# A two-layer relational graph network and a graph attention layer: the sort by source moved into layer 1's gathers, its plan between the halves of table 2, four store buffers, and attention scalars four blocks at a time

## The chip, the cores and the metric

The kernel runs on one core of one Trainium2 chip. The metric is the device time of one execution in microseconds. A core has five engines with an instruction stream each: TensorE (PE), VectorE (DVE), ScalarE (ACT), GpSimd (POOL) and SyncE (SP), which only issues transfers here. They meet through semaphores. "Gathers" are indirect transfers that POOL issues, 128 rows each.

## The reference

There are N = 6250 nodes with 64 features and 206250 directed edges (src, dst, type), of 65 types. Two layers of a relational network come first, then one layer of attention with 8 heads over the same edges; each of the two parts is added to its input and normed.

```python
def _rgcn_layer(x, src, dst, edge_type, W, Wl):          # called twice
    xw = jnp.einsum('nd,rdh->rnh', x, W)
    msg = xw[edge_type, src]
    key = dst * r + edge_type
    cnt = segment_sum(ones, key)
    norm = 1.0 / maximum(cnt[key], 1.0)
    agg = segment_sum(msg * norm[:, None], dst)
    return relu(agg + x @ Wl)
# x = layernorm(x + rgcn(rgcn(x)))
def _gat_forward(atom_features, edges, W, a, merge_kernel):
    h = einsum('nf,hfu->nhu', atom_features, W)
    scores = leaky_relu(alpha_src[src] + alpha_dst[dst], 0.2)   # 8 scalars a node: h . a
    att = exp(clip(scores, -2, 2))
    out = segment_sum(h[dst] * (att / segment_sum(att, src)[src]), src)
    return leaky_relu(out.reshape(N, -1) @ merge_kernel, 0.2)
# x = layernorm(x + gat(x))
```

## The kernel before

Nodes are handled in NB = 49 blocks of 128. Edges are kept as 1664 columns of 128 (CB), padded so that a column belongs to one block.

**Layer 1.** PE multiplies every block of x by all 66 matrices (65 types and the self matrix): 12 products of 352 columns, in two half-blocks of six (`multiply_half`). ACT copies each from one of four PSUM banks into a store buffer (`empty_half`, L394), two buffers in all, and SP stores a full buffer into `message_table` in DRAM (`store_table`, L368). A half-block can be copied only when its buffer's last store has landed (`half_row_stored`). Meanwhile DVE sorts the edges by destination: a merge network of minimum and maximum instructions over 1664 columns (`exchange` L969 and L970, `mirrored` L976 and L977, `facing` L982 and L983, `merge` L1010). From stage 8 on, the sort works in two column groups (of 8 and of 5 blocks) and alternates between columns and rows, so PE has to transpose the blocks (`turn_blocks`) and ACT has to copy them back (`take_blocks`), 46 times. In PE's and ACT's order these turns stand between half-blocks of the table, one turn and one half-block in turn.

Then come the gathers. A half is 8 columns of edges; there are 208 halves for each layer. For each half ACT copies 8 index columns (`load_indices`, L503), POOL issues a tick instruction (L511) and 8 gathers from the table (L513), DVE makes 8 weighted one-hot matrices (`weighted_onehots`, L535), and PE adds the messages into PSUM (`sum_messages`, L525). Two sets of 8 slots are in flight; `used` tells that PE has finished a half.

**Layer 2** does the same from the hidden rows `hs`: table 2, then gathers. While table 2 is built, DVE sorts the edges again, this time by source. The order is written out by hand in each engine:

```python
empty(act, 1, hs, 0, BEFORE2)                  # BEFORE2 = 10 half-blocks
for m in range(WEIGHTS):                       # 46 turns
    take_blocks(act, m, 1)
    empty(act, 1, hs, BEFORE2 + m, BEFORE2 + m + 1)
```

After the sort, first nodes go to DRAM and come back to all partitions; DVE makes masks from them (L1233, L1239). Then the **plan** is made, with the table's products all issued: in four parts, PE multiplies masks by ones (L799) and picks source numbers with one-hot choices (L805), which DVE makes from the result (L1248 to L1261). ACT copies two results (L698, L699), and only behind these stand layer 2's index copies.

**Between layer 2 and attention** DVE adds the sums to `hs` (L1206), applies the ReLU (L1207), adds x, and norms (`normed`, L1278 to L1286), while POOL clears the 128 x 25480 arena (L1399). Then for each of the 49 blocks ACT copies the rows, PE transposes them (L822), ACT copies that back, PE multiplies by 16 columns (L826) and DVE takes two times 8 scalars. `node_rows` (features, 1, 8 scalars) and `source_parts` are stored; POOL waits for both.

**Attention.** POOL gathers 1632 columns of `node_rows` (L1413) through a ring of 64 slots, SP counting the landed ones (L630) after it has issued 20 loads of residual rows (L622). PE, ACT and DVE make scores, exponentials and weighted sums in batches of 8 columns (among them L1333).

Of the kernel before, what the change touches and what calls it, by code (L numbers as in the profile page):

```python
# [121 lines left out]
def gnn_program(nc, x, src, dst, typ, W1, Wl1, W2, Wl2, W, a, merge, consts, out):  # L122
    with ExitStack() as ctx:
# [49 lines left out]
        asrc = ring[:, 3200:3200 + NB * H].rearrange("p (b h) -> p b h", h=H)  # L173
        asrcb = ring[:, 3600:3600 + NB * HP // 2].bitcast(BF16).rearrange("p (b h) -> p b h", h=HP)
        ohw = ohr.rearrange("p u e -> p (u e)")

# [40 lines left out]
        stage = [carve(TH * TC) for _ in range(2)]  # L217
# [10 lines left out]
        ends, edges, back = x2w[:, 1024:1024 + 4 * NH], x2w[0:NH, 0:4 * P], x2w[0:NH, 4 * P:6 * P]  # L228
        first_key, last_key = element[0:1, :], ohw[0:1, 0:CB]
# [73 lines left out]
        alpha_rows_in = sem("alpha_rows_in")  # L303
# [50 lines left out]
        half_row_stored = [sem(f"half_row_stored{c}") for c in range(2)]  # L354
# [3 lines left out]

        def store_table(sp, l):
            tv = table.rearrange("(b p r) f -> b p (r f)", p=P, r=R)  # L360
            @passes(sp, NB)
            def _(b):
                for h in range(2):
                    w = TH * TC - (D if h else 0)

                    k = h * TH + TH - 1
                    wait(sp, bank_emptied[k % TB], b * (2 * TH // TB) + (emptied(k, l) + 1))
                    sp.dma_start(tv[bass.ds(b, 1), :, h * TH * TC:h * TH * TC + w].rearrange("b p c -> (b p) c"),  # L368
                                 stage[h][:, 0:w]).then_inc(half_row_stored[h], 16)

        def wait_table(eng, l):
            for h in range(2):
                eng.wait_ge(half_row_stored[h], 16 * NB * (l + 1))
# [10 lines left out]
        def empty_half(act, l, rows, b, buf, h, ahead):  # L384
# [3 lines left out]
            wait(act, half_row_stored[h], b * 16 + l * 16 * NB)  # L388
            for c in range(TH):
# [4 lines left out]
                ins = nc.scalar.copy(stage[h][:, c * TC:c * TC + w], bank(k % TB, w))  # L394
# [37 lines left out]
        BEFORE2 = 10  # L432
# [33 lines left out]

        def turn_blocks(pe, m, l=0):

            pe.wait_ge(rows_sorted, m + 1 + l * (WEIGHTS + 2))
            blocks = sources(m)  # L470
            for j, chunk in enumerate(chunks(m % 2)):
                n = chunks_by(m) + j + l * chunks_by(WEIGHTS + 2)
                wait(pe, blocks_back, n - 2)
                for k in range(len(chunk)):
                    ins = pe.transpose(bank(5 + n % 3)[:, k * P:k * P + P], blocks[4 * j + k], ident)  # L475
                ins.then_inc(blocks_turned, 1)

        def take_blocks(act, m, l=0):

            for j, chunk in enumerate(chunks(m % 2)):  # L480
                n = chunks_by(m) + j + l * chunks_by(WEIGHTS + 2)
                act.wait_ge(blocks_turned, n + 1)
                w = len(chunk) * P
                nc.scalar.copy(landing(m, l)[:, chunk[0] * P:chunk[0] * P + w], bank(5 + n % 3, w)).then_inc(blocks_back, 1)  # L484


# [9 lines left out]

        def load_indices(act, l):
            @passes(act, NJ)
            def _(i):
                for h in range(2):  # L500

                    wait(act, used[h], i + l * NJ)
                    nc.scalar.copy(idxr[:, h * HALF:(h + 1) * HALF], idx1[:, bass.ds(i * U + h * HALF, HALF)]).then_inc(ready[h], 1)  # L503
# [12 lines left out]

        def sum_messages(pe, l):
            @passes(pe, NJ)
            def _(i):
                for h in range(2):  # L520
                    wait(pe, weighed[h], i + (l * NJ + 1))
                    at = tile_values(pe, binrow, i, h, NB - 1)
                    for k in range(h * HALF, (h + 1) * HALF):
                        wait(pe, slot[k], i * 16 + 16 * (GATHERED[l] + 1))
                        ins = pe.matmul(ps[:, bass.ds(at[k - h * HALF] * D, D)], ohr[:, k, :], payr[:, k, 0:D],  # L525
                                        start=False, stop=False, skip_group_check=True)
                    ins.then_inc(used[h], 1)

        def weighted_onehots(dve, l):
            @passes(dve, NJ)  # L530
            def _(i):
                for h in range(2):
                    wait(dve, used[h], i + l * NJ)
                    for k in range(h * HALF, (h + 1) * HALF):
                        ins = nc.vector.tensor_scalar(ohr[:, k, :], iota, lo_f[:, bass.ds(i * U + k, 1)],  # L535
                                                      norm[:, bass.ds(i * U + k, 1)], ALU.is_equal, ALU.mult)
                    ins.then_inc(weighed[h], 1)
# [31 lines left out]
        def summed(k, u):  # L569
            return bank(4 + k % 2 * 2 + u // 4)[:, u % 4 * P:u % 4 * P + ZW]  # L570

# [3 lines left out]
        def _(sp):  # L575
# [34 lines left out]
            sp.wait_ge(alpha_copied, NB)  # L610
# [34 lines left out]

        @block.scalar
        def _(act):
            act.wait_ge(pads_written, 1)
            for t, d in ((src_i, src), (typ_i, typ)):
                act.dma_start(t[:, 0:FULL], d[0:FULL * P].rearrange("(p c) -> p c", c=FULL)).then_inc(edges_loaded, 16)  # L650
                act.dma_start(t[0:REST, FULL:FULL + 1], d[FULL * P:E].rearrange("(p c) -> p c", c=1)).then_inc(edges_loaded, 16)
            act.dma_start(element, consts[:, C_I:C_END]).then_inc(edges_loaded, 16)
            act.wait_ge(x_loaded, 32)
            take_rows(act, 0, xs, 0)
            take_turned(act, 0, 0, 0)

            empty(act, 0, xs, 0, BEFORE)
            for m in range(WEIGHTS):
                take_blocks(act, m)
                empty(act, 0, xs, BEFORE + m, BEFORE + m + 1)  # L660
# [800 lines left out]
```

## Time and profile before

| | |
|---|---|
| time, median of 3 runs | 7959.62 us (7951.25 to 7959.99) |
| the profiled execution's own time | 7962.49 us |
| its span | 7960.7 us, 89287 instructions |
| busy: PE, DVE, ACT, POOL | 4493.7, 3310.7, 1064.8, 4981.6 us |
| mean DMA rate | 50 GB/s |

The span runs from the first to the last instruction. Busy is the time in which an engine had an instruction at work; waiting on semaphores is not in it. The idle time of an instruction is put down in brackets to what released it. "issue" there means that nothing in the profile was waited for. PE's products in 32-bit floats show as two records each.

### The profile page before, as it was taken

Reading aid. Unit: us, or ns where it says so; the run is one execution under the profiler, and the core shown is the slowest. Engines: PE = TensorE matmul, PEld = TensorE weight load, DVE = VectorE, ACT = ScalarE, POOL = GpSimd, SP = SyncE. Lnnn points to the kernel's source line nnn. Section 1 sums busy time; section 2 is a strip of 40 time slices with the busy share of each in tenths; the row PEclk is TensorE's granted clock in tenths of the full one; section 3 lists DMA queues with packets and bytes.
Section 4 is the critical chain, followed back from the end, with each engine's and each line's share of the span. In section 5 each row is a group of like instructions: output and inputs, shape, how many; then the busy total and the mean of one; then the engine's idle time right before and its main releaser. Section 6 shows DMA issues by size and latency. Waiting matters only on the chain. (4 is left out here: it accounts for less than half of the span.)

```text
span 7960.7 us, 89287 instructions
## 1 busy us (share of the span) xinstructions
PE 4493.7 (56%) x18634; PEld 3387.9 (43%) x18635; DVE 3310.7 (42%) x10454; ACT 1064.8 (13%) x2734; POOL 4981.6 (63%) x5585
## 2 busy tenths in 40 slices
PE   5756555555555565755555555554455555555555
PEld 3434333333333333443333333333455555555555
DVE  8892222222222289222222222223455555555555
ACT  4531000000000043500000000000111111111112
POOL 0005777777777600077777777775577777777772
PEclk8766555555555576955555555555555555555556
DMA  6333111111111232511111111112411111111112
GB/s 214 150 129 118 26 26 26 26 26 26 26 26 26 38 161 113 240 26 26 26 26 26 26 26 26 26 26 14 40 29 28 29 28 29 28 29 29 29 29 18
DMA packets 242267, 401.49 MB, mean 50 GB/s; under 512 B 134664, under 2 KB 136278, under 8 KB 216924
## 3 DMA queue, kind: packets, MB, share of 16 engines
q0 software_dynamic: 158720, 170.37, 11.8%
q1 hardware_dynamic: 82344, 225.26, 8.1%
q10 hardware_dynamic: 948, 3.44, 0.1%
q14 instruction: 215, 1.76, 0.1%
q8 instruction: 40, 0.66, 0.0%
HBM read 186.22 MB, written 212.51 MB: 50 GB/s over the span
## 5 line engine op out<-in xcount | busy, mean ns | idle before, releaser
L513 POOL DMA_INDIRECT ring<-message_table,idxr x3328 | 3162.4, 950 | 950.4 <-issue 780.5
L525 PE MATMUL ps<-ring,ohr 128*128 128x64 f32 x6656 | 2265.3, 445 | 1958.6 <-DMA ring<-message_table,idxr 1943.2
L525 PEld LDWEIGHTS ps<-ring,ohr 128*128 128x128 f32 x6656 | 1664.3, 311 | 2559.5 <-issue 2557.7
L535 DVE TENSOR_SCALAR ohr<-cst,arena 128x128 f32<-128x128 f32 x3328 | 892.2, 350 | 3271.1 <-PE ps L525 3271.0
L1413 POOL DMA_INDIRECT ring<-node_rows,wbuf x1632 | 1661.4, 1018 | 466.1 <-issue 391.2
L847 PE MATMUL ps<-ring,ohr 128*128 x4032 | 925.0, 421 | 93.8 <-DVE ohr L1333 93.8
L847 PEld LDWEIGHTS ps<-ring,ohr 128*128 128x128 f32 x4032 | 878.8, 330 | 162.9 <-issue 162.9
L511 POOL TENSOR_TENSOR tick<-tick 1x1 f32<-1x1 f32 x416 | 76.8, 185 | 1285.6 <-DMA message_table<-arena 652.6
L838 PE MATMUL ps<-identb,wbuf 128*16 128x128 bf16 x2016 | 257.2, 309 | 876.7 <-DVE wbuf L1325 876.7
L419 PE MATMUL ps<-wbuf,xrT 64*128 64x352 f32 x2352 | 667.2, 613 | 40.3 <-ACT arena L394 39.2
L1361 DVE TENSOR_TENSOR arena<-arena,ps 128x65 f32 x2016 | 449.2, 223 | 496.7 <-issue 240.4
L503 ACT COPY idxr<-arena 128x8 int32 (+1 forms) x416 | 82.0, 198 | 4091.5 <-PE ps L525 4091.5
L838 PEld LDWEIGHTS ps<-identb,wbuf 128*16 128x16 bf16 x2016 | 186.9, 125 | 901.5 <-DVE wbuf L1325 825.6
L394 ACT COPY arena<-ps 128x352 f32<-128x352 f32 (+1 forms) x1176 | 450.8, 460 | 280.1 <-PE ps L419 203.2
L419 PEld LDWEIGHTS ps<-wbuf,xrT 64*128 64x128 f32 x2352 | 357.8, 231 | 247.2 <-ACT arena L394 113.2
L722 ACT COPY rowplan<-ps 16x1024 bf16<-16x1024 bf16 x252 | 252.4, 1002 | 1369.2 <-PE ps L838 1369.2
L969 DVE TENSOR_TENSOR arena<-arena 128x512 f32<-128x512 f32 (+2 forms) x546 | 341.5, 625 | 40.0 <-ACT arena L484 13.9
L1348 DVE TENSOR_TENSOR wbuf<-wbuf,ring 128x8 f32<-128x8 f32 x2016 | 272.5, 170 | 158.2 <-SPq L630 103.8
L970 DVE TENSOR_TENSOR arena<-arena 128x512 f32<-128x512 f32 (+2 forms) x546 | 337.1, 617 | 0.0
L1333 DVE TENSOR_TENSOR ohr<-wbuf 128x1024 f32<-128x1024 bf16 x252 | 307.1, 1219 | 0.8 <-DVE arena L1361 0.6
L475 PE MATMUL ps<-cst,arena 128*128 128x128 f32 x611 | 132.4, 381 | 251.3 <-DVEq L1081 251.1
L475 PEld LDWEIGHTS ps<-cst,arena 128*128 128x128 f32 x611 | 100.3, 195 | 321.2 <-DVEq L1081 310.0
(217 smaller groups left out, 1694.7 us busy)
## 6 DMA issues: line engine op xcount, KB each, us to landing
message_table<-arena SPq DMA_DIRECT2D x98, 1056.0 KB, 3.9
message_table<-arena SPq DMA_DIRECT2D x98, 1024.0 KB, 3.9
ring<-message_table,idxr POOLq DMA_INDIRECT x3328, 2.4
ring<-node_rows,wbuf POOLq DMA_INDIRECT x1632, 2.4
wbuf<-in_L_gnn_W SPq DMA_DIRECT2D x4, 1040.0 KB, 9.8
node_rows<-x2w SPq DMA_DIRECT2D x1, 1788.5 KB, 22.3
arena<-in_dst SPq DMA_DIRECT2D x2, 805.5 KB
x2w<-node_rows SPq DMA_DIRECT2D x16, 96.0 KB
```

Source lines behind the costliest of these rows:

```text
L394: ins = nc.scalar.copy(stage[h][:, c * TC:c * TC + w], bank(k % TB, w))
L419: pe.matmul(bank(k % TB, TC), xrT[q, buf, :], wbuf[q, k * TC:k * TC + TC], start=True, stop=True).then_inc(table_product, 1)
L513: nc.gpsimd.indirect_dma_start(payr[:, k, 0:D], None, table, bass.IndirectOffsetOnAxis(ap=idxr[:, k:k + 1], axis=0),).then_inc(slot[k], 16)
L525: ins = pe.matmul(ps[:, bass.ds(at[k - h * HALF] * D, D)], ohr[:, k, :], payr[:, k, 0:D], start=False, stop=False, skip_group_check=True)
L535: ins = nc.vector.tensor_scalar(ohr[:, k, :], iota, lo_f[:, bass.ds(i * U + k, 1)], norm[:, bass.ds(i * U + k, 1)], ALU.is_equal, ALU.mult)
L838: ins = pe.transpose(bank(u % 2, 512, WIN).bitcast(BF16)[:, j * P:j * P + P], oh[:, u % 4, j, :], identb[:, :])
L847: ins = pe.matmul(summed(u, j), woh[:, u % 2, j, :, :].rearrange("p n h -> p (n h)"), ring[:, bass.ds(slots[j], ZW)], start=True, stop=True)
L969: both(V.tensor_tensor(yv[:, :, 0, :], xv[:, :, 0, :], xv[:, :, 1, :], ALU.min), V.tensor_tensor(yv[:, :, 1, :], xv[:, :, 0, :], xv[:, :, ...
L970: V.tensor_tensor(yv[:, :, 1, :], xv[:, :, 0, :], xv[:, :, 1, :], ALU.max))
L1333: V.tensor_tensor(woh[:, g % 2, :, :, :], oh[:, g, :, :, None].to_broadcast([P, GB, WIN, H]), att[:, g, :, None, :].to_broadcast([P, GB, W ...
L1361: ins = V.tensor_tensor(z, z, summed((u - 3) % 4, j), ALU.add)
L1413: nc.gpsimd.indirect_dma_start(ring[:, t % RB * RW:t % RB * RW + RW], None, node_rows, bass.IndirectOffsetOnAxis(ap=dst_of[:, t:t + 1], ax ...
```

## The change

1. The sort by source becomes a generator, `by_sources`, that yields the columns done after each step. In layer 1's gathers DVE makes a half's one-hot matrices and then takes steps of the sort until 3000 columns are done or blocks have to be turned, from half 6 on. PE's and ACT's turns stand in the order of the halves, one turn ahead of that half's sums, through one PSUM bank (7) instead of three.
2. The order of table 2 has no turns left. The plan stands in PE's order between half-blocks 16 and 32, two half-blocks at a time between its steps.
3. Table 2 has four store buffers: two more lie in `x2w` and in the one-hot space `ohw`. DVE waits for all stores before it clears the sums of layer 2.
4. The last ReLU is folded into the addition of x.
5. The attention scalars go through in 13 groups of four blocks: PE transposes straight from `x2`, ACT copies 512 columns, PE makes four products, DVE takes two copies. POOL no longer waits for the store of `source_parts`.

The core of the diff (ACT's and PE's other lines are moved in the file and otherwise as they were):

```diff
-        stage = [carve(TH * TC) for _ in range(2)]
+        stages = [carve(TH * TC) for _ in range(2)] + [x2w[:, 0:TH * TC], ohw[:, 0:TH * TC - D]]
...
-        half_row_stored = [sem(f"half_row_stored{c}") for c in range(2)]
+        half_row_stored = [sem(f"half_row_stored{c}") for c in range(4)]
...
-            wait(act, half_row_stored[h], b * 16 + l * 16 * NB)
+            q = (2 * b + h) % (4 if l else 2)
+            wait(act, half_row_stored[q], 16 * (b if l == 0 else stores(0, q) + (2 * b + h) // 4))
...
-        BEFORE2 = 10
+        SORT_FROM = 6
+        SHARE = 3000
+        PLAN = 16
...
+        def turned(n, l):
+            return bank(7 if l else 5 + n % 3)
...
+            def by_sources():
+                dve.wait_ge(edges2_loaded, 64)
+                node_bits(dst_i)
+                yield 3 * CB
...
+                yield from sort_words()
...
+            layer_start(0)
+            work = by_sources()
+            for j in range(2 * NJ):
+                weigh_half(dve, 0, j // 2, j % 2)
+                share = SHARE if j >= SORT_FROM else 0
+                while share > 0:
+                    columns = next(work, None)
+                    if columns == TURN:
+                        turned_in.append(j)
+                    share = share - columns if columns else 0
+            layer_end(0)
+            V.tensor_scalar(hs, hs, 0.0, None, ALU.max).then_inc(layer1_out, 1)
...
+            wait_table(dve, 1)
+            layer_start(1)
+            weighted_onehots(dve, 1)
+            layer_end(1)
...
-            link(V.tensor_tensor(xs, xs, hs, ALU.add))
+            link(V.scalar_tensor_tensor(xs, hs, 0.0, xs, ALU.max, ALU.add))
...
+            for g, blocks in enumerate(GA):
+                n = len(blocks)
+                z = bank(6 + g % 2, n * 2 * H).rearrange("p (b h) -> p b h", h=2 * H)
+                dve.wait_ge(alpha_product, g + 1)
+                V.tensor_copy(x2[:, blocks[0]:blocks[0] + n, D + 1:RW], z[:, :, H:2 * H])
+                V.tensor_copy(asrc[:, blocks[0]:blocks[0] + n, :], z[:, :, 0:H]).then_inc(alpha_copied, 1)
```

In ACT's order:

```diff
+            for j in range(2 * NJ):
+                load_half(act, 0, j // 2, j % 2)
+                for m, at in enumerate(turned_in):
+                    if at == j - 1:
+                        take_blocks(act, m, 1)
```

In PE's order:

```diff
+            for j in range(2 * NJ):
+                for m, at in enumerate(turned_in):
+                    if at == j:
+                        turn_blocks(pe, m, 1)
+                sum_half(pe, 0, j // 2, j % 2)
...
+            multiply(pe, 1, 0, PLAN)
+            pe.wait_ge(step_masks_ready, 1)
+            pe.wait_ge(source_parts_ready, 2)
...
+                ins.then_inc(steps_summed, 1)
+                multiply(pe, 1, PLAN + 4 * c, PLAN + 4 * c + 2)
+                for h in holding(c):
...
+                multiply(pe, 1, PLAN + 4 * c + 2, PLAN + 4 * c + 4)
...
+            multiply(pe, 1, PLAN + 16, 2 * NB)
```

In POOL's order:

```diff
-            pool.wait_ge(parts_stored, 16)
```

## Rows read from the trace of the kernel before

**Rows 1.** Stage windows: start:end, length, busy PE, PEld, DVE, ACT, POOL, clock, DMA share, GB/s.
```profile
653.00:2763.00 2110.00, 1133.06 (x3339) 832.79 (x3338) 449.76 (x1669) 40.68 (x206) 1618.50 (x1872) 0.50 0.15 28
2763.00:3332.00 569.00, 398.37 (x1524) 233.59 (x1524) 414.16 (x721) 289.06 (x824) 0.00 (x0) 0.76 0.44 183
5634.00:7812.00 2178.00, 1254.32 (x8022) 1130.35 (x8022) 1268.77 (x5237) 317.74 (x503) 1707.63 (x1821) 0.50 0.17 29
```

**Rows 2.** Timeline in layer 1's gathers: start, length, engine, line, operation.
```profile
670.17 1.96 PE L525 MATMUL ps<-ring,ohr 128*128 128x64 f32 x8 [0.46 <-DMA ring<-message_table,idxr]
...
697.31 0.96 POOL L513 DMA_INDIRECT ring<-message_table,idxr  x1 [0.15 <-issue]
...
698.57 0.94 POOL L513 DMA_INDIRECT ring<-message_table,idxr  x1 [0.30 <-issue]
...
699.42 0.20 ACT L503 COPY idxr<-arena 128x8 int32 x1 [9.94 <-PE ps L525]
...
707.02 0.18 POOL L511 TENSOR_TENSOR tick<-tick 1x1 f32<-1x1 f32 x1
```

**Rows 3.** Timeline where layer 2's gathers begin.
```profile
3376.28 0.95 POOL L511 TENSOR_TENSOR tick<-tick 1x1 f32<-1x1 f32 x1 [625.66 <-ACT idxr L503]
```

**Rows 4.** Groups of DVE's instructions from 2776 to 3216: busy us, mean ns, idle before.
```profile
L969 DVE TENSOR_TENSOR arena<-arena 128x512 f32<-128x512 f32 (+2 forms) x273 | 170.7, 625 | 19.9 <-ACT arena L484 6.9 <-DVE arena L970 3.4 <-DVE arena L1010 0.9
...
L1233 DVE TENSOR_SCALAR_CACHE_REDUCE arena<-arena,cst 128x1664 f32<-128x1664 f32 x4 | 7.8, 1946 | 5.5 <-DMA arena<-first_nodes 5.4
...
L977 DVE TENSOR_TENSOR arena<-arena 128x832 f32<-128x832 f32 x7 | 7.1, 1018 | 0.0
```

**Rows 5.** Timeline of DVE in the sort.
```profile
2897.42 0.69 DVE L969 TENSOR_TENSOR arena<-arena 128x512 f32<-128x512 f32 x1
...
2898.74 0.69 DVE L969 TENSOR_TENSOR arena<-arena 128x512 f32<-128x512 f32 x1
```

**Rows 6.** Timeline in the attention stage.
```profile
5672.28 1.22 DVE L1333 TENSOR_TENSOR ohr<-wbuf 128x1024 f32<-128x1024 bf16 x1
5672.32 2.00 POOL L1413 DMA_INDIRECT ring<-node_rows,wbuf  x1 [0.31 <-issue]
```

**Rows 7.** Timeline of ACT, table 2: its start, and after the sort.
```profile
2768.47 0.30 ACT L378 COPY xr<-xh 128x128 f32<-128x128 f32 x1 [31.19 <-DVE xh L1207]
...
2771.63 1.29 ACT L394 COPY arena<-ps 128x352 f32<-128x352 f32 x3 [1.77 <-PE ps L419]
...
3302.89 2.18 ACT L394 COPY arena<-ps 128x352 f32<-128x352 f32 x6 [1.14 <-DMA message_table<-arena]
...
3305.70 2.23 ACT L394 COPY arena<-ps 128x352 f32<-128x352 f32 x6 [0.33 <-PE ps L419]
...
3309.24 2.18 ACT L394 COPY arena<-ps 128x352 f32<-128x352 f32 x6 [1.13 <-DMA message_table<-arena]
```

**Rows 8.** Window of table 2 after the sort, columns as in the stage windows.
```profile
3296.00:3322.00 26.00, 21.93 (x101) 14.69 (x100) 0.00 (x0) 19.55 (x60) 0.00 (x0) 1.00 0.81 334
```

**Rows 9.** Timeline between layer 2's sums and the attention stage.
```profile
5487.88 21.33 POOL L1399 MEMSET arena<- 128x25480 f32 x1 [12.22 <-issue]
5491.34 19.52 DVE L1207 TENSOR_SCALAR xh<-xh 128x3136 f32<-128x3136 f32 x1
...
5517.81 0.19 DVE L1279 TENSOR_SCALAR stat<-stat 128x49 f32<-128x49 f32 x1
...
5533.25 0.45 PE L822 MATMUL ps<-cst,xr 128*128 128x128 f32 x1 [45.48 <-ACT xr L709]
...
5604.24 0.38 SPq L611 DMA_DIRECT2D node_rows<-x2w  x1
```

**Rows 10.** Groups of the plan's matrix products on PE.
```profile
L805 PE MATMUL ps<-arena 128*128 128x504 bf16 x50 | 18.2, 541 | 13.9 <-DVE arena L1257 13.9
...
L799 PE MATMUL ps<-arena,onesb 128*128 128x504 bf16 x16 | 4.9, 439 | 2.3 <-DVE arena L1261 2.3
```

**Rows 11.** Timeline of POOL early in the attention stage.
```profile
5658.95 0.18 POOL L1411 TENSOR_TENSOR tick<-tick 1x1 f32<-1x1 f32 x1 [5.01 <-SPq L630]
```

More of the change, by code:

```diff
@@ L368, in _ @@
                     sp.dma_start(tv[bass.ds(b, 1), :, h * TH * TC:h * TH * TC + w].rearrange("b p c -> (b p) c"),
-                                 stage[h][:, 0:w]).then_inc(half_row_stored[h], 16)
+                                 stages[h][:, 0:w]).then_inc(half_row_stored[h], 16)
         def wait_table(eng, l):
-            for h in range(2):
-                eng.wait_ge(half_row_stored[h], 16 * NB * (l + 1))
+            for q in range(4):
+                wait(eng, half_row_stored[q], 16 * stores(l, q))
         def take_rows(act, l, rows, b):
@@ L393, in empty_half @@
                 w = TC - (D if last else 0)
-                ins = nc.scalar.copy(stage[h][:, c * TC:c * TC + w], bank(k % TB, w))
+                ins = nc.scalar.copy(stages[q][:, c * TC:c * TC + w], bank(k % TB, w))
                 if last:
@@ L495, in row_values, with load_half @@
                 skip_runtime_bounds_check_because="the chip counts at most NB - 1 bins before any tile")[1]
+        def load_half(act, l, i, h):
+            wait(act, used[h], i + l * NJ)
+            nc.scalar.copy(idxr[:, h * HALF:(h + 1) * HALF], idx1[:, bass.ds(i * U + h * HALF, HALF)]).then_inc(ready[h], 1)
         def load_indices(act, l):
@@ L500, in _ @@
                 for h in range(2):
[L502 to L503 removed]
+                    load_half(act, l, i, h)
         def gather_rows(pool, l):
@@ L515, in _, with sum_half @@
                         ).then_inc(slot[k], 16)
+        def sum_half(pe, l, i, h):
+            wait(pe, weighed[h], i + (l * NJ + 1))
+            at = tile_values(pe, binrow, i, h, NB - 1)
+            for k in range(h * HALF, (h + 1) * HALF):
+                wait(pe, slot[k], i * 16 + 16 * (GATHERED[l] + 1))
+                ins = pe.matmul(ps[:, bass.ds(at[k - h * HALF] * D, D)], ohr[:, k, :], payr[:, k, 0:D],
+                                start=False, stop=False, skip_group_check=True)
+            ins.then_inc(used[h], 1)
         def sum_messages(pe, l):
@@ L520, in _, with weigh_half @@
                 for h in range(2):
[L521 to L527, printed above, removed]
+                    sum_half(pe, l, i, h)
+        def weigh_half(dve, l, i, h):
+            wait(dve, used[h], i + l * NJ)
+            for k in range(h * HALF, (h + 1) * HALF):
+                ins = nc.vector.tensor_scalar(ohr[:, k, :], iota, lo_f[:, bass.ds(i * U + k, 1)],
+                                              norm[:, bass.ds(i * U + k, 1)], ALU.is_equal, ALU.mult)
+            ins.then_inc(weighed[h], 1)
         def weighted_onehots(dve, l):
@@ L532, in _ @@
                 for h in range(2):
[L533 to L537, printed above, removed]
+                    weigh_half(dve, l, i, h)
         def bin_sizes(pe):
@@ L570, in summed @@
             return bank(4 + k % 2 * 2 + u // 4)[:, u % 4 * P:u % 4 * P + ZW]
+        GA = [range(g, min(g + 4, NB)) for g in range(0, NB, 4)]
+        NA = len(GA)
+        alphaT = [ohw[0:D, 512 * k:512 * k + 512] for k in range(2)]
         NJG = [4 if g == NG - 1 else 8 for g in range(NG)]
@@ L1110, in sort_words @@
                             signal()
-            sort_words()
+                            yield TURN
+            for _ in sort_words():
+                pass
             r3 = lambda t: t.rearrange("p (h c) -> p h c", c=P)
@@ new lines, in _ @@
+            layer_start(0)
[8 more added lines that the diff above has]
+                    share = share - columns if columns else 0
+            assert next(work, None) is None and len(turned_in) == WEIGHTS and turned_in[-1] < 2 * NJ - 8
```

516 lines of the change are left out of this document (258 added, 258 removed).

## The prediction

> **What bounds the kernel now.** I read the page's 40 slices first: two long flat stretches with POOL at 7 tenths and DVE at 2, a third with everything half busy, and a short dense stretch ahead of each of the first two. Cutting the span at the stage borders gives [rows 1]: in layer 1's gathers (2110 us) POOL is busy 1618 us and DVE 450; in the stretch where table 2 is built (569 us) POOL does nothing, and PE, DVE and ACT are each busy only 289 to 414 us; the attention stage is 2178 us. The timeline inside the gathers shows why POOL sets their pace [rows 2]: a gather takes 0.94 us of POOL and the next starts 1.26 us after it, the idle time put down to "issue". ACT's index copy for a later half comes 7.6 us before POOL's tick. So PE, ACT and DVE may each be some 7 us late in a half without POOL noticing, and 208 halves of about 10.05 us make the stage.
>
> Between the two gather stages POOL waits 625.66 us [rows 3]. What ends that wait is a chain of two things: DVE's sort by source, to which the half-blocks of table 2 are tied (46 turns of sorted blocks stand in PE's order, one ahead of each half-block), and then the plan, for which PE has already finished the table.
>
> **Part 1: the sort moves under layer 1's gathers.** By the list of groups, the seven groups of compares sum to 399 us, from L969's 170.7 to L977's 7.1 [rows 4]. In the new place DVE does up to 3000 columns after each half's weights, from half 6 on. Counted by the loop's own rule (a share ends once it passes 3000 columns, or at a turn), that takes halves 6 to 127 of 208, the last turn at 122: 122 halves, 3.3 us of compares each. A full share is three steps of 1.32 us [rows 5], and two shares hold merges as well, some 8 us. Behind about 2 us of weights, that leaves DVE half idle. PE gets at most one turn a half, ahead of its sums: eight transposes at 0.45 us [rows 9] and ACT's copies, some 4.5 us. A backlog of eight sums then takes 4 us (four took 1.96 [rows 2]). That is under 10, and ACT's turn copies stand behind its index copy, so I cost PE, ACT and DVE at nothing; POOL's 7 us of slack covers them. Without it 46 turns would cost up to 207 us.
>
> What is not free is POOL against DVE. In the attention stage L1333, a DVE TENSOR_TENSOR with both inputs in SBUF, starts at 5672.28 and takes 1.22 us; the gather that starts at 5672.32 takes 2.00 us instead of 0.94 [rows 6]. It ends 0.82 us after L1333 does, as if it had stood until then. The compares also have both inputs in SBUF, and last 0.69 or 1.0 us. No row shows gathers beside a sort. The lower bound is nothing, if only that one form blocks; the upper all 399 us of compares. I take the mechanism of the row. A gather makes its request early, and the next one follows 1.24 us after a grant. At random, 399/1226 of the 976 gathers would meet a compare with half of 0.62 us left: 99 us. But a pair of 512-wide compares comes every 1.32 us, so after a first wait of about 0.3 us the next requests fall about 0.1 us ahead of an end: near 0.55 us a half, 60 us in 108 halves. The 14 halves of 832-wide compares cost about 1 us each, and ten 1664-wide instructions 0.6 us each. Together **80 us**, nearer to the row than to either bound.
> The Trainium skill, "SBUF — State Buffer", section "Who interferes with whom", says that a DVE instruction with two SBUF inputs contends with a GpSimd instruction that reads SBUF. The trace agrees for L1333 (2.00 us). The same section reports a probe in which tensor_tensor did not stall a DMA; by that sentence the 80 would be 0.
>
> **Part 2: table 2 without the sort, with four store buffers.** Before, ACT's first copy of rows is at 2768.47 [rows 7] and POOL's tick at 3376.28 [rows 3]: 608 us. Where the sort was over, a pair of half-blocks took 6.35 us (3302.89 to 3309.24), 3.17 each; in it ACT stood 1.13 us for a store ("DMA message_table<-arena") and 0.33 for PE [rows 7]. Four buffers let a store land two half-blocks later, so that wait goes; PE or the DMA engines are late next. ACT's own work, 2.18 + 2.23 us for twelve copies and some 0.3 for three small ones beside them, gives 2.35 a half-block as the lower bound; 3.17 is the upper. The DMA share there is 0.81 at 334 GB/s [rows 8], so 3.17 us move 1.06 MB and a full queue (412) would need 2.6 us. I take 2.75: the 2.6, and some waits for PE left. 98 x 2.75 = 270 us. The plan now stands in PE's order between half-blocks 16 and 32; its matmuls, 18.2 + 4.9 us [rows 10], I add whole, since PE is nearly full there. DVE's work between them lies under the two half-blocks placed for it. DVE's masks need some 13 us after the first nodes are spread (7.8 of it L1233 [rows 4]), against 44 us for 16 half-blocks: hidden. 3.2 us pass before the first copy (2768.47 to 2771.63 [rows 7]) and about 5 after the last, for ACT's two plan copies and the index copies beside the last store. Sum 270 + 23 + 8 = 301, gain **307 us** (266 at 3.17, 347 at 2.35). DVE's new wait for all stores has only its own clearing of the sums and the first weights behind it, some 5 us, and POOL has two halves of slots (20 us) free then: nothing.
>
> **Part 3: between layer 2's sums and attention.** The ReLU L1207 took 19.52 us, while POOL cleared the arena for 21.33 us [rows 9]. It is folded into the addition that followed. L1279, a small instruction of the same kind, then comes at about 5498, and probably stands for POOL until 5509.2 instead; it started at 5517.81, so the gain is **9 us** (5 if even the memset ahead of it stands, 20 if nothing does). The attention scalars took from 5533.25 to 5604.24 [rows 9], 71 us: 49 rounds in which PE, ACT and DVE wait for each other. Now there are 13 groups: four transposes (0.45 + 3 x 0.25) and four matmuls of two records at 0.25 [rows 2] are 3.2 us of PE, and the copies run beside them: 12.25 x 3.2 + 2 = 41 us, gain **30 us** (18 if nothing overlaps on PE, 45 if the transposes hide). That POOL no longer waits for the parts' store I cost at nothing: it starts some 7 us earlier, but after 16 gathers it stands for SP's count of tiles until 5658.95 [rows 11], and SP issues the same loads ahead of that in both kernels.
>
> **Sum.** 307 + 9 + 30 - 80 = 266 us. Against the profiled execution's own 7962.5 (span 7960.7, and 1.8 around it) that gives 7696.5; the median of the three runs is 2.9 lower, within the 9 us by which they differ. I say **7696 us**. 0.2% (16 us) is about what can be told from no change.
>
> **Rivals.**
> *The compares block nothing*, gathers keep their pace: 7616. For it: L1333 reads a bf16 input, repeated, and no long plain compare stands beside a gather. Against: its 2.00 us. 15%.
> *POOL stands for both compares of a step*: about 200 us in place of 80: 7816. For it: two of 0.69 us fit into 1.32 [rows 5], so the second starts before the first has ended, and may let nothing in between. 12%.
> *POOL stands for the whole share* (the other side): nothing gets in between DVE's compares as long as one follows another. Price 399 us, with parts 2 and 3 as above: 8015, slower by 53. It decides from 2.8 us a half in 122 halves. Against: L1333 let POOL in at its end. 5%.
> *The stores set table 2's pace*: 3.17 us remain: 7738. For it: the DMA share of 0.81; against: that leaves a fifth free. 15%.
> The Trainium skill, "SBUF — State Buffer", section "A bandwidth-pool intuition that's wrong", puts a core's HBM path at about 358 GB/s; by it a half-block would take 2.97 us and the time be 7718 (an estimate from that page). The 334 GB/s, with waits in it, neither show nor exclude that.
>
> **How the numbers follow.** The forecast has the remaining 53%, with a range of its own from 7650 to 7750. The range leaves out the two costly lock cases (17%) and takes in the others: 7600 to 7790. Faster by over 0.2%: 0.93; within 0.2%: 0.02; slower: 0.05.
>
> **What would show it.** POOL's mean gather in halves 6 to 127 near 1.02 us, and 0.94 after; layer 1's stage near 2190 us. Table 2's stretch near 300 us, no DMA wait ahead of ACT's copies, POOL's tick near 3376 + 80 - 307 = 3149. Scalars in about 41 us. The prediction is wrong if gathers of 2 us come in rows, if ACT's copies still stand behind stores, or if index copies come late because PE stands in a turn.

## The result, and the profile after

The changed kernel takes 7666.07 us (median of four runs, 7658.15 to 7668.84) against 7957.52 us on the same chip (7951.25 to 7959.99): a ratio of 0.9633, 95% interval 0.9617 to 0.9650. The forecast was 7696 us, with a range from 7600 to 7790. The profiled execution of after is the fastest of its four (7658.15, span 7656.2), so the two profiles lie 304.5 us apart, the medians 291.

The first two stages of [rows 1], cut at the new borders (columns as there):

```profile
649.00:2829.00 2180.00, 1175.42 (x3635) 876.31 (x3635) 834.06 (x2370) 87.17 (x298) 1688.12 (x1871) 0.50 0.16 28
2829.00:3114.00 285.00, 271.17 (x1295) 166.32 (x1295) 48.72 (x73) 239.82 (x739) 0.18 (x1) 0.97 0.90 370
```

Layer 1's gathers are 70 us longer, with DVE at 834 us in place of 450; the stretch of table 2 is half as long, and in it PE is busy 271 of 285 us, the DMA share 0.90 in place of 0.44.

The 70 us are longer gathers. Here are the groups of layer 1's 1664 gathers, before and after (busy us, mean ns, idle us before them):

```profile
L513 POOL DMA_INDIRECT ring<-message_table,idxr x1664 | 1580.5, 950 | 475.4 <-issue 391.4 <-ACT idxr L503 60.0
L538 POOL DMA_INDIRECT ring<-message_table,idxr x1664 | 1650.2, 992 | 475.4 <-issue 398.3 <-ACT idxr L522 52.7
```

Their busy time grew by 69.7 us and POOL's idle time ahead of them not at all, so nothing else made POOL wait. Why a gather becomes longer stands in the timeline of POOL and DVE in half 7, the first with 832-wide compares:

```profile
732.17 0.98 POOL L538 DMA_INDIRECT ring<-message_table,idxr  x1 [0.30 <-issue]
732.50 1.02 DVE L779 TENSOR_TENSOR arena<-arena 128x832 f32<-128x832 f32 x1
733.44 1.02 DVE L780 TENSOR_TENSOR arena<-arena 128x832 f32<-128x832 f32 x1
733.45 1.82 POOL L538 DMA_INDIRECT ring<-message_table,idxr  x1 [0.30 <-issue]
```

The gather at 732.17 has a compare beside it from 0.33 us behind its start on, and takes 0.98 us. The one at 733.45 starts with L780, takes 1.82 us and ends at 735.27, 0.81 us after L780's end at 734.46; beside L1333 it was 0.82 [rows 6].

Table 2, in ACT's timeline (the lines that answer to [rows 7]), POOL's tick [rows 3], and a window with the queues:

```profile
2846.92 2.23 ACT L408 COPY ohr<-ps 128x352 f32<-128x352 f32 x6
...
2849.32 1.20 ACT L408 COPY arena<-ps 128x352 f32<-128x352 f32 x3
2850.83 1.16 ACT L408 COPY arena<-ps 128x352 f32<-128x352 f32 x3 [0.31 <-PE ps L433]
...
2852.02 2.23 ACT L408 COPY arena<-ps 128x352 f32<-128x352 f32 x6
```
```profile
3113.51 0.18 POOL L536 TENSOR_TENSOR tick<-tick 1x1 f32<-1x1 f32 x1 [297.53 <-DMA message_table<-arena]
```
```profile
3080.00:3106.00 26.00, 26.00 (x131) 17.22 (x128) 0.00 (x0) 24.75 (x78) 0.00 (x0) 1.00 1.01 419
```

A pair of half-blocks takes 5.10 us (2846.92 to 2852.02), 2.55 each; no DMA wait stands ahead of a copy, here or anywhere in this table, only 0.31 us of PE. Late in the stretch PE is busy 26.0 of 26 us and the queues are full too (share 1.01, 419 GB/s, against 0.81 and 334 in [rows 8]). From ACT's first copy of rows, now at 2834.13, to POOL's tick it is 279.4 us against 608.

Between layer 2's sums and the attention stage, the lines that answer to [rows 9] and [rows 11]. The first line is of the kernel before: the norm's last product, to which L1126 answers after:

```profile
5529.40 3.42 DVE L1286 TENSOR_TENSOR x2w<-xh,stat 128x3136 f32<-128x3136 f32 x1
```
```profile
5220.40 21.33 POOL L1474 MEMSET arena<- 128x25480 f32 x1 [12.88 <-issue]
5223.85 3.42 DVE L1128 SCALAR_TENSOR_TENSOR xh<-xh 128x3136 f32<-128x3136 f32 x1
5227.37 3.37 DVE L1118 TENSOR_REDUCE stat<-xh 128x49 f32<-128x3136 f32 x1
...
5230.77 11.01 DVE L1119 TENSOR_SCALAR stat<-stat 128x49 f32<-128x49 f32 x1
...
5253.18 3.42 DVE L1126 TENSOR_TENSOR x2w<-xh,stat 128x3136 f32<-128x3136 f32 x1
...
5256.75 1.89 PE L1403 MATMUL ps<-cst,x2w 128*64 128x128 f32 x8 [36.46 <-DVE x2w L1126]
```
```profile
5291.43 0.38 SPq L646 DMA_DIRECT2D node_rows<-x2w  x1
5293.82 11.05 SPq L648 DMA_DIRECT2D source_parts<-ohr  x1
5322.53 0.34 SPq L650 DMA_DIRECT2D xh<-source_parts  x1
5322.91 22.90 SPq L657 DMA_DIRECT2D x2w<-node_rows  x16
```
```profile
5348.73 0.18 POOL L1485 TENSOR_TENSOR tick<-tick 1x1 f32<-1x1 f32 x1 [12.58 <-SPq L665]
```

L1119 stands 11.01 us, to the end of POOL's memset at 5241.73, while the 3136-wide addition and reduction ahead of it ran beside that memset. From the memset's start to the norm's last product it is 32.8 us (5220.40 to 5253.18), 41.5 before. The scalars take 34.7 us (5256.75 to 5291.43; 71.0 before). POOL then stands 12.58 us behind its sixteenth gather, while SP issues its loads: 57.3 us from the store of node_rows to that tick, 54.7 before.

| Stage | predicted, us | measured, us |
|---|---|---|
| layer 1's gathers | 80 lost | 70 lost |
| table 2's stretch | 307 won | 328 won |
| ReLU folded | 9 won | 8.7 won |
| attention scalars | 30 won | 36.3 won |
| attention's start | 0 | 2.6 lost |

Layer 1 also began 4.3 us earlier (648.77 against 653.09), ahead of anything that was changed; it starts between 644 and 656 us in the runs below. Together these are 305 us, against 304.5 between the profiles. Two parts that the table leaves out nearly cancel: layer 2's gathers are 4.7 us shorter, and the attention stage behind POOL's third tick is 5.7 longer. No run here explains them.

### The profile page after: what moved, and what is told of

Read it like the earlier page. It is cut to its first block and busy times, and to the rows that moved or that the text cites. A ratio compares the mean times of both kernels' runs of the same rounds, so it can differ in the third digit from the quotient of the medians.

```text
span 7656.2 us, 84930 instructions
## 1 busy us (share of the span) xinstructions
PE 4365.1 (57%) x18634; PEld 3350.5 (44%) x18635; DVE 3276.9 (43%) x10381; ACT 1039.3 (14%) x2649; POOL 5051.4 (66%) x5585
## 5 line engine op out<-in xcount | busy, mean ns | idle before, releaser
L538 POOL DMA_INDIRECT ring<-message_table,idxr x3328 | 3227.4, 970 | 950.6 <-issue 788.5
L547 PE MATMUL ps<-ring,ohr 128*128 128x64 f32 x6656 | 2237.1, 444 | 1952.0 <-DMA ring<-message_table,idxr 1927.7
L522 ACT COPY idxr<-arena 128x8 int32<-128x8 int32 (+1 forms) x416 | 82.0, 198 | 4039.5 <-PE ps L547 4039.5
L433 PE MATMUL ps<-wbuf,xrT 64*128 64x352 f32 x2352 | 582.0, 558 | 16.4 <-ACT arena L408 15.3
L433 PEld LDWEIGHTS ps<-wbuf,xrT 64*128 64x128 f32 x2352 | 332.6, 209 | 191.6 <-ACT arena L408 70.2
L408 ACT COPY arena<-ps 128x352 f32<-128x352 f32 x888 | 340.1, 469 | 176.7 <-PE ps L433 141.6
L495 PE MATMUL ps<-cst,arena 128*128 128x128 f32 x611 | 152.3, 403 | 145.5 <-DVEq L887 114.3
```

Of the source, the lines that this page charges most:

```text
L408: ins = nc.scalar.copy(stages[q][:, c * TC:c * TC + w], bank(k % TB, w))
L433: pe.matmul(bank(k % TB, TC), xrT[q, buf, :], wbuf[q, k * TC:k * TC + TC], start=True, stop=True).then_inc(table_product, 1)
L538: nc.gpsimd.indirect_dma_start(payr[:, k, 0:D], None, table, bass.IndirectOffsetOnAxis(ap=idxr[:, k:k + 1], axis=0),).then_inc(slot[k], 16)
```

## The experiments

The theory is the prediction's: the time moved in these parts and for these reasons. The rivals stand with each run. Each run has its ratio to the kernel before on the same chip. A difference to the changed kernel is the difference of its ratio and 0.9633, times 7957.5 us. In the code, `pass_no` is 0 in the sort by destination and 1 in the sort by source.

**Which instructions hold gathers.** One-input copies of the same shapes in place of the compares:

```diff
+                if pass_no[0]:
+                    both(*(V.tensor_reduce(yv[:, :, s, :], xv[:, :, s, :, None], AX.X, ALU.max) for s in range(2)))
+                    return
...
```

> In the sort by source each pair of compares becomes two copies of the same shapes, written as reductions over an axis of one, so that an instruction of the same length reads one SBUF input in place of two; the turns, the transposes and the shares stay. The edges are thus not sorted (the first nodes of the tiles are replaced by evenly spaced ones, so that the plan stays well formed), the output isn't the reference's and attention is not read; only layer 1's gathers are. Theory (a gather stands while VectorE runs a compare with two SBUF inputs): the stage from the first tick to the first instruction of the next table falls from 2180 us to about 2112, the gathers' mean of layer 1 from 1.00 to 0.945 us. Rival (the 70 us are the load of the shares: VectorE late with the weights, PE's and ACT's turns, the semaphores): 2170 to 2185 as in the changed kernel.

The timeline beside the first copies:

```profile
735.81 0.98 POOL L538 DMA_INDIRECT ring<-message_table,idxr  x1 [0.30 <-issue]
736.14 3.92 DVE L785 TENSOR_REDUCE arena<-arena 128x832 f32<-128x832 f32 x4
737.10 0.95 POOL L538 DMA_INDIRECT ring<-message_table,idxr  x1 [0.30 <-issue]
738.35 0.95 POOL L538 DMA_INDIRECT ring<-message_table,idxr  x1 [0.30 <-issue]
739.60 0.95 POOL L538 DMA_INDIRECT ring<-message_table,idxr  x1 [0.30 <-issue]
```

Four copies of 832 columns in 3.92 us, and no gather is held. The stage, from the first tick to DVE's addition of the sums, is 2127.1 us: 53 of the 70 us are gone, with the same turns and the same time on DVE. The expected 2112 left out that the 1664-wide instructions are still there which pack each edge into one word to be sorted and take its fields out again. The table below shows it: POOL's ticks, in us behind the first tick of layer 1 in each kernel's own timeline.

| half | before | after | one input | cut in two | timed | no pause |
|---|---|---|---|---|---|---|
| 6 | 63.99 | 67.78 | 67.78 | 67.65 | 67.62 | 67.33 |
| 24 | 245.23 | 274.18 | 250.78 | 270.71 | 254.30 | 267.35 |
| 120 | 1211.69 | 1274.63 | 1220.00 | 1282.35 | 1226.48 | 1297.88 |
| 127 | 1282.17 | 1351.88 | 1297.13 | 1359.42 | 1297.39 | 1373.85 |
| 207 | 2087.50 | 2157.18 | 2103.83 | 2165.76 | 2109.64 | 2196.34 |

With one input the kernel is behind by 3.8 us at half 6 and 5.6 at half 24 (the words), and loses 6.6 more from half 120 to 127 (the fields); after has the same steps, 3.8 at half 6 and 6.8 for the fields.

The fields also limit what this run shows. A reduction with one input holds no gather, but some of the fields' instructions with one input do. In the changed kernel:

```profile
1960.39 1.03 DVE L1038 TENSOR_SCALAR arena<-arena 128x1664 f32<-128x1664 int32 x1
1960.78 1.45 POOL L538 DMA_INDIRECT ring<-message_table,idxr  x1 [0.30 <-issue]
```

L1038 reads one tensor and ends at 1961.42; the gather ends 0.81 us after that. It goes through 1664 columns in 1.03 us, where a reduction takes 0.98 for 832.

**Every compare twice.**

```diff
+                for t in range(1 + pass_no[0]):
+                    both(*(V.tensor_tensor(o, a, b, op) if scale is None else V.scalar_tensor_tensor(o, a, scale, b, ALU.mult, op)
+                           for o, op in ((lo, ALU.min), (hi, ALU.max))))
...
```

> Each pair of compares of the sort by source is run twice with the same inputs and outputs; nothing else changes. Theory (the cost is gathers standing behind compares): the layer 1 stage grows by as much again as it did, 70 us (55 to 85), total about 7736 us. Rival (the cost comes from the turns and semaphores, whose number stays): 0 to 10 us, total 7666 to 7676. Rival (the shares now make VectorE late with the weights): over 120 us, with PE waiting for the weights.

7763.91 us, ratio 0.9748 (0.9733 to 0.9763): 92 us more. The stage grew by 92 us too. The mean gather of both layers went from 970 to 992 ns over 3328 (73 us) and POOL's tick, itself a small instruction of POOL, from 183 to 228 ns over 416 (19 us). So the compares cost, with the number of turns as it was; the size lies above the 55 to 85 us expected.

**Every compare cut in two.**

```diff
+                n = 2 if pass_no[0] else 1
+                ins = [V.tensor_tensor(o, i, j, op) if scale is None else V.scalar_tensor_tensor(o, i, scale, j, ALU.mult, op)
+                       for out, op in ((lo, ALU.min), (hi, ALU.max))
+                       for o, i, j in zip(*(parts(t, n) for t in (out, a, b)))]
+                both(ins[0], ins[-1])
...
```

> Each compare of the sort by source is cut into two instructions of half the size. In the changed kernel's trace a gather stands only where a compare is running 0.13 to 0.30 us after the gather's recorded start, and then until that one compare ends; so the price is the rest of one compare, and a shorter compare costs less. Theory: the 832-wide pairs cost 0.75 us each and become 416-wide, the 512-wide of 0.68 us become about 0.41; of the 70 us about 40 stay, total about 7636 (7625 to 7650). Rival (the cost goes by the time that VectorE spends in compares, which grows by some 0.14 us for each instruction added): total 7666 to 7690.

7677.19 us, ratio 0.9641 (0.9628 to 0.9654): no gain, as the rival said. The table shows 3.5 us won up to half 24, where 832 became 416, and more than that lost behind it. The gathers beside the first pieces:

```profile
728.88 1.96 POOL L538 DMA_INDIRECT ring<-message_table,idxr  x1 [0.30 <-issue]
731.14 1.32 POOL L538 DMA_INDIRECT ring<-message_table,idxr  x1 [0.30 <-issue]
```
```profile
727.93 4.22 DVE L778 TENSOR_TENSOR arena<-arena 128x416 f32<-128x416 f32 x8
```

Eight pieces of 0.53 us follow one another without a gap. The gather at 728.88 ended at 730.84; by the 0.81 it was let in at 730.03, 1.15 us after its start, and so stood for more than one piece. What I had assumed, that a gather waits only for the rest of the one instruction that is running, doesn't always hold in such a row: of the 182 gathers that a piece held in halves 6 to 127, 28 stood past its end. In the changed kernel too, 11 of 223 stood to the end of the pair's second compare.

**Compares timed behind a gather's start.** What is left of the theory is where a compare stands against a gather. DVE waits for a landed gather, runs a small one-input reduction as a pause, then the compare (`beat` stands ahead of each):

```diff
-        SHARE = 3000
+        SHARE = 4200
...
+            def beat():
...
+                    dve.wait_ge(slot[k], 16 * times)
+                    pad[0] += 1
+                    V.tensor_reduce(x2w[:, 3216 + pad[0] % 8:3217 + pad[0] % 8], cst[:, 0:224], AX.X, ALU.max).then_inc(v, 1)
+                    links[0] += 1
...
```

> Each compare of the sort by source first waits for a landed gather and then for a small reduction of 128 x 224 elements, so that compares start about 0.3 us after a gather's recorded start, one to a gather, six to a half; shares get 4200 columns. Theory (a gather is held only where a compare runs at one point early in the gather, so a compare that starts behind that point and ends before the next gather's is free; in the changed kernel gathers with a compare that starts 0.30 us or more behind their start took 0.94 to 0.98 us): of the 70 us in layer 1 only the words' and fields' instructions (3.8 and 6.7 us) and a little of the 832-wide pairs stay, 15 to 25 us; total about 7617 us (7605 to 7640). Rival (what counts is how much time VectorE spends in compares, wherever they start): 7660 to 7680.

7618.35 us, ratio 0.9575 (0.9562 to 0.9588): 46 us less than the changed kernel.

```profile
1242.17 0.39 DVE L779 TENSOR_REDUCE x2w<-cst 128x1 f32<-128x224 f32 x1 [0.35 <-DMA ring<-message_table,idxr]
1242.18 0.94 POOL L538 DMA_INDIRECT ring<-message_table,idxr  x1 [0.30 <-issue]
1242.47 0.68 DVE L787 TENSOR_TENSOR arena<-arena 128x512 f32<-128x512 f32 x1
...
1243.43 0.94 POOL L538 DMA_INDIRECT ring<-message_table,idxr  x1 [0.30 <-ACT idxr L522]
```

The same compare of 0.68 us, 0.29 us behind the gather's start, costs nothing: 0.94 and 0.94. By the table 22 us are left at half 207: 9 up to half 24, with the words, 6 from there to 120, and 7 behind 127, where the fields now come.

**The same without the pause.** Against the timed kernel:

```diff
-                    pad[0] += 1
-                    V.tensor_reduce(x2w[:, 3216 + pad[0] % 8:3217 + pad[0] % 8], cst[:, 0:224], AX.X, ALU.max).then_inc(v, 1)
-                    links[0] += 1
```

> As with the timed compares, but without the small reduction between a gather's landing and the compare: the same number of compares, one to a landed gather, each now starting about 0.0 to 0.1 us behind the recorded start of the next gather, not 0.3. Theory (the gather needs its turn at one point within about 0.15 us of its recorded start): many compares are running at that point, each of these holds its gather for its whole length of 0.45 to 1 us, and the layer 1 stage grows by 60 to 250 us over the timed kernel, total 7680 to 7870. Rival (all that helped was one compare to a gather, with rests between them, wherever it starts): 7615 to 7635.

7730.96 us, ratio 0.9707 (0.9692 to 0.9722): 105 us more than with the pause, for less work on DVE. By the table 87 of them are in layer 1; the rest stands in the attention stage, which the edit leaves alone.

```profile
1195.84 0.73 DVE L784 TENSOR_TENSOR arena<-arena 128x512 f32<-128x512 f32 x1 [0.85 <-DMA ring<-message_table,idxr]
1195.85 0.94 POOL L538 DMA_INDIRECT ring<-message_table,idxr  x1 [0.30 <-issue]
1197.05 0.69 DVE L784 TENSOR_TENSOR arena<-arena 128x512 f32<-128x512 f32 x1 [0.48 <-DMA ring<-message_table,idxr]
1197.10 1.46 POOL L538 DMA_INDIRECT ring<-message_table,idxr  x1 [0.30 <-issue]
```

The first compare starts 0.01 us ahead of its gather and costs nothing. The second starts 0.05 us ahead and ends at 1197.74; its gather ends 0.82 us after that, at 1198.56. The whole trace has this edge, in halves 6 to 127: of 285 gathers with a single compare that began more than 0.045 us ahead of them and still ran 0.14 us behind their start, 262 took 1.00 us or more; of 220 whose compare began later, up to 0.2 us behind them, one did. So neither the number of compares nor rests between them decide, but whether a compare that has already begun is still running in the first moments of a gather. The total came as expected, but not for the reason given: compares 0.0 to 0.1 us behind a gather's start, which were expected to hold it, do not; many simply began earlier than that.

**Two store buffers again.**

```diff
-                    sp.dma_start(tv[b, :, h * TH * TC:h * TH * TC + w], stages[n % 4][:, 0:w]).then_inc(half_row_stored[n % 4], 16)
+                    sp.dma_start(tv[b, :, h * TH * TC:h * TH * TC + w], stages[n % 2][:, 0:w]).then_inc(half_row_stored[n % 2], 16)
...
-            q = (2 * b + h) % (4 if l else 2)
...
+            q = h
...
```

> The second table's half-blocks go through two store buffers again; the sort stays under the gathers and the plan between the halves. Theory (without the sort, two buffers make each half-block wait for its store as at the end of the kernel before's table, 3.17 us a half-block against 2.55): 98 x 0.62 = 61 us more, total about 7727 us. Rival (the sort alone had held the table back, the buffers give nothing): within 10 us of 7666.

7735.6 us, ratio 0.9710 (0.9695 to 0.9725): 61 us more. DMA waits stand ahead of ACT's copies again, and POOL waits 360.29 us in place of 297.53:

```profile
2996.98 2.23 ACT L408 COPY arena<-ps 128x352 f32<-128x352 f32 x6 [1.65 <-DMA message_table<-arena]
...
3004.10 1.16 ACT L408 COPY arena<-ps 128x352 f32<-128x352 f32 x3 [2.21 <-DMA message_table<-arena]
```
```profile
3185.63 0.18 POOL L536 TENSOR_TENSOR tick<-tick 1x1 f32<-1x1 f32 x1 [360.29 <-DMA message_table<-arena]
```

So about 62 of the 328 us are the buffers'.

**The plan behind the table.**

```diff
-            multiply(pe, 1, 0, PLAN)
+            multiply(pe, 1, 0, 2 * NB)
...
-                multiply(pe, 1, PLAN + 4 * c, PLAN + 4 * c + 2)
...
-                multiply(pe, 1, PLAN + 4 * c + 2, PLAN + 4 * c + 4)
...
-            multiply(pe, 1, PLAN + 16, 2 * NB)
```

> The plan's steps on PE come behind all 98 half-blocks of the second table, not between them; nothing else changes. Theory (the plan's chain over PE and VectorE, four rounds of about 10 us and a tail of 5, hides between the halves in the changed kernel, and ScalarE's index copies for the gathers stand behind it): it would lie open behind the table, 35 to 50 us more, total about 7708 us. Rival (the wait for the last stores and the copies behind the table hide it): 7664 to 7672.

7695.97 us, ratio 0.9658 (0.9643 to 0.9672): 20 us more, between theory and rival. Its interval overlaps that of the changed kernel, but the trace agrees: from ACT's first copy of rows to POOL's tick it is 298.1 us, 279.4 in after.

```profile
2842.46 0.30 ACT L391 COPY xr<-xh 128x128 f32<-128x128 f32 x1 [31.83 <-DVE xh L1065]
...
3097.12 0.25 ACT L411 COPY xh<-ps 128x64 f32<-128x64 f32 x1
3136.88 1.87 ACT L1282 COPY wbuf<-arena 128x2016 bf16<-128x2016 bf16 x1 [39.51 <-DVE arena L1098]
```

The 39.51 us of the plan do lie open, as the theory said, but the table is now done 254.9 us after ACT's first copy of rows, against 272.5 in after (2834.13 to 3106.67). So between the half-blocks the plan is not hidden but only cheaper: it costs 17.6 us there, and about 20 more behind the table.

**Attention scalars one block at a time.**

```diff
-        GA = [range(g, min(g + 4, NB)) for g in range(0, NB, 4)]
+        GA = [range(g, g + 1) for g in range(NB)]
```

> The attention scalars go one block at a time through the changed kernel's loop (49 groups of one instead of 13 of up to four). Theory (each group pays a chain of about 1.4 us over PE, ACT, PE and VectorE whatever its size, as in the kernel before): 49 x 1.45 = 71 us against 34.7, total about 7702 us (7695 to 7708). Rival (the two banks and two buffers, not the grouping, brought the gain; a block alone then costs 0.7 us): 7664 to 7672.

7674.36 us, ratio 0.9645 (0.9630 to 0.9660). My theory fell, and the trace has the sizes. From the first transpose to the store of node_rows it is 43.9 us (5259.74 to 5303.67), 0.9 us a block, against 34.7 in groups of four and 71.0 before. So 27 of the 36 us come from the new loop (two banks, two buffers, no copy by ACT ahead of the transpose), and 9 from the grouping. Which of the loop's features brought the 27 was not tried.

**The mean without its small instruction.**

```diff
-                link(V.tensor_scalar(stat[:, 0, 0:n], stat[:, 0, 0:n], 1.0 / D, None, ALU.mult))
-                link(V.tensor_tensor(y, y, stat[:, 0, 0:n, None].to_broadcast([P, n, D]), ALU.subtract))
+                link(V.scalar_tensor_tensor(y, stat[:, 0, 0:n, None].to_broadcast([P, n, D]), -1.0 / D, y, ALU.mult, ALU.add))
```

> In the layer norms the 49-wide product of the row sums with 1/64 is left out; its factor goes into the subtraction as the scalar of a scalar_tensor_tensor. Theory (that small instruction stands 11.01 us until POOL's memset of 21.33 us ends, while the two-input instructions ahead of it run beside the memset): the norm ends about 10 us sooner and so does everything behind it, 7666 to about 7656 (7653 to 7659); the next small instruction, the variance's, may stand for the last microsecond of the memset. Rival (any VectorE instruction at that place stands for the memset): no change, 7666; then the subtraction would be seen to take about 14 us.

7657.15 us, ratio 0.9621 (0.9608 to 0.9634); its interval overlaps that of the changed kernel, so the trace decides:

```profile
5234.03 3.42 DVE L1119 SCALAR_TENSOR_TENSOR xh<-stat,xh 128x3136 f32<-128x3136 f32 x1
...
5244.40 0.63 DVE L1122 TENSOR_SCALAR stat<-stat 128x49 f32<-128x49 f32 x1
...
5245.84 3.42 DVE L1125 TENSOR_TENSOR x2w<-xh,stat 128x3136 f32<-128x3136 f32 x1
```

The subtraction takes 3.42 us beside the memset, which runs from 5223.66 to 5244.99, and the variance's small instruction stands for its rest. From the memset's start to the norm's last product it is 22.2 us, 32.8 in after.

**SP's loads between the first counts.**

```diff
+            def count(i):
+                for k in range(U):
+                    sp.wait_ge(slot[k], i * 16 + 16 * (GATHERED[2] + 1)).then_inc(tiles_in, 1)
+                    if isinstance(i, int) and k % 3 < 2 and loads:
+                        sp.dma_start(*loads.pop(0)).then_inc(residual_loaded, 16)
+            for i in range(2):
+                count(i)
```

> SP's 20 loads of the residual are issued two to every three tiles between the first 32 counts of landed tiles, not ahead of the first count. Theory (POOL stands 12.58 us behind its sixteenth tile until SP has issued the loads and counts): that stand goes, the rest of the attention is paced by POOL's gathers; total 7666 to about 7654 (7651 to 7658). Rival (the pipeline behind the gathers, not POOL, sets the pace of the first batches, or the loads delay the counts as much as before): 7663 to 7669.

7655.61 us, ratio 0.9620 (0.9607 to 0.9633), 10 us less; the intervals overlap here too, and the trace shows it. POOL's third tick of attention no longer waits:

```profile
5322.87 0.18 POOL L1487 TENSOR_TENSOR tick<-tick 1x1 f32<-1x1 f32 x1 [76.06 <-DMA node_rows<-x2w]
5332.94 0.18 POOL L1487 TENSOR_TENSOR tick<-tick 1x1 f32<-1x1 f32 x1
5342.99 0.28 POOL L1487 TENSOR_TENSOR tick<-tick 1x1 f32<-1x1 f32 x1
```

It comes 20.1 us after the first, 32.6 in after.

**The three together** (timed compares, mean, loads):

> The timed compares, the mean's factor in the subtraction and the spread loads in one kernel. Theory (three separate stands of POOL and VectorE, in three stages one after another, so their gains add): 7666 - 48 - 9 - 10 = about 7599 us (7592 to 7607). Rival (one gain eats another, as when the norm's earlier end only meets a later stand at the loads): 7608 to 7618.

7603.76 us, ratio 0.9545 (0.9532 to 0.9558): 70 us less than the changed kernel, and its interval lies clear of that kernel's. The three gains of 46, 10 and 10 add up, within a few us.

## Why the prediction was right

*What bounds it.* Right: the 7 us by which index copies lead were enough. Where no compare is in the way POOL keeps the pace of [rows 2], with turns on PE and ACT beside it: with one-input copies, halves 24 to 120 took 969.2 us, before 966.5.

*The lock, 80 us.* The mechanism was right: a gather stands until a compare ends, and ends 0.81 us after that. Three runs show it: one-input reductions of the same shapes hold no gather, twice the compares cost 92 us more, and the same compares elsewhere in a gather's time cost, in layer 1 by the table, 48 us less or 39 more. That the sum came near was in part luck, since two errors offset. In halves 24 to 120 the loss was 34 us, 0.35 us a half, where the prediction had 60 from an assumed phase (the place in a gather's time at which a compare begins). Up to half 24 it was 29 us and from half 120 on 7, 36 together, where it had some 20 for the wide halves, the words and the fields. The phase was the weak step: it was argued, not read, and the no-pause run shows how much hangs on it. Of the signs that were named, the mean gather in halves 6 to 127 came out right, 1.016 us for 1.02:

```profile
L538 POOL DMA_INDIRECT ring<-message_table,idxr x976 | 991.2, 1016 | 278.5 <-issue 233.7 <-ACT idxr L522 30.2
```

The Trainium skill, "SBUF — State Buffer", section "Who interferes with whom", was right in both its statements on inputs here: two SBUF inputs contend with a GpSimd instruction that reads SBUF (1.82 us beside a compare), and tensor_reduce does not (0.95). Its probe in which tensor_tensor did not stall a DMA is not what these indirect transfers did.

*Rivals.* "The compares block nothing" would have given 0; "both compares of a step" 200; "the whole share" 399. The 70 us exclude all three as the rule. The second was not idle, though: 11 gathers in the changed kernel stood for both compares of a step, which cost some 7 of the 70 us, and more did in the pieces.

*Table 2, 307 us.* The term that was off is the rate: 2.55 us a half-block, not 2.75. The prediction's own 2.6 for a full queue fits, and the waits for PE that it added to that cost nothing on top, since PE and queue are full at the same time. Which of the two sets the 2.55 is not shown; the waits in the trace are ACT's for PE, none is for a store. With the plan at 17.6 us for 23 (the granted clock was 1.00, 2.4 GHz, around its products, and 0.72 to 0.82 around those of [rows 10]), it won 21 us more than forecast. "The stores set the pace" is excluded by two buffers against four: 61 us. The 358 GB/s for the path to HBM of the Trainium skill, "SBUF — State Buffer", section "A bandwidth-pool intuition that's wrong", do not fit: 419 GB/s were moved by this one core.

*The fold, 9 us.* Right, with L1119 in the place named (the prediction's L1279): it came 10.4 us behind the memset's start, where the prediction had 10, and stood to the memset's end.

*The scalars, 30 us.* Right within 6, and by luck: the grouping, on which the working was built, gave 9 us of it, and the rest of the new loop 27. A right sum did not show that.

*POOL's missing wait, 0.* Near: POOL starts 4.5 us earlier behind the store of node_rows (the prediction had 7) and stands for SP, 2.6 us longer in all. The stand could be removed by order alone.

## What to carry to other kernels

Before work is moved beside indirect transfers, find out which of its instructions hold a transfer: here those with two SBUF inputs, and some wide ones with one. The price is set by these and by where they fall in a gather's time, not by how busy the engine is. Where such instructions can't be avoided, hang each on the landing of a transfer and test a pause; here a shift of a few hundredths of a microsecond decided, and shorter pieces gave nothing. And undo the parts one at a time even where the sum came out right: most of the scalars' gain came from another feature of the edit than the one that had been costed.

## What the hardware showed that was not expected

- A gather can be held only early in its time, with a sharp edge: a single compare that began 0.01 us ahead of its recorded start left it at 0.94 us, one that began 0.05 us ahead held it to the compare's end, and 0.81 us more. The pause of 0.39 us was worth 105 us in the whole kernel, 87 of them in layer 1.
- Where compares follow without a gap, a held gather is mostly let in at the first end, but not always: in a row of pieces one stood for 1.15 us, past the end of a 0.53 us piece, and 11 of 223 in the changed kernel stood past the first of a pair. Why is open; it was not tried further.
- One-input instructions differ: a TENSOR_SCALAR of 1664 columns held a gather (1.45 us), TENSOR_REDUCEs of 832 columns held none (0.95 us).
- POOL's memset held a one-input TENSOR_SCALAR of 49 columns for 11.01 us, but not a TENSOR_REDUCE (3.37 us), nor instructions with two inputs (3.42 us).
- A queue of 1.06 MB stores held 419 GB/s at a DMA share of 1.01, with PE busy 26.0 of 26 us.
